# Scores ahead of wh in the routing stage, and constant multiplications in TensorE's pauses

## The diff under test

In each step TensorE does wh of a group one step later, behind att; the scores of that group now come ahead of its wh. ScalarE's order follows: the copy of wh stands ahead of h, and ex = Exp(hp) stands behind the ReLU of the scores instead of ahead of it. TensorE gets 20 multiplications of constants at the start, 5 of 512 columns in each step ahead of the wait for h, into the bank of hT, and 3 of 512 columns in each routing step ahead of the wait for the picks, into the bank of the ranks. The results are overwritten.

```diff
@@ ScalarE
+            def normalize(g, q):
+
+                if group(g):
+                    act.wait_ge(s_nbias, g + 1)
+                    if since(g, 2):
+                        act.wait_ge(s_hT_ps, g - 1)
+                    act.nop(nofuse=True)
+                    for b in range(GB):
+                        last = act.activation(h[:, q, b, :], x1_of(g, b), ACT.Identity, bias=nbias[:, q, b:b + 1],
+                                              scale=rinv[:, q, b:b + 1])
+                    last.then_inc(s_h, 1)
...
-                g, q = s, k % 2
-                if group(g):
-                    act.wait_ge(s_hp, g + 1)
-                    act.activation(ex[:, q, :, :], hp[:, q, :, :], ACT.Exp).then_inc(s_ex, 1)
...
-                    act.copy(wh[:, q, :, :], ps_wh).then_inc(s_wh, 1)
+                if s < 0:
+                    normalize(s + 3, (k + 3) % 2)
...
                     act.activation(e_sc[:, q, :, :], ps_s, ACT.Relu, scale=SLOPE - 1.0).then_inc(s_relu, 1)
+                g, q = s, k % 2
+                if group(g):
+                    act.wait_ge(s_hp, g + 1)
+                    act.activation(ex[:, q, :, :], hp[:, q, :, :], ACT.Exp).then_inc(s_ex, 1)
...
-                g, q = s + 3, (k + 3) % 2
-                if group(g):
-                    act.wait_ge(s_nbias, g + 1)
+                g, q = s + 2, k % 2
+                if group(g):
+                    act.wait_ge(s_wh_ps, g + 1)
                     if since(g, 2):
-                        act.wait_ge(s_hT_ps, g - 1)
...
+                        act.wait_ge(s_att_ps, g - 1)
+                    act.copy(wh[:, q, :, :], ps_wh).then_inc(s_wh, 1)
+                if s >= 0:
+                    normalize(s + 3, (k + 3) % 2)
@@ TensorE
             pe.wait_ge(s_const, 16)
+            for n in range(20):
+                pe.matmul(ps[:, 0, 0:128], ident[:, :], ident[:, :], start=True, stop=True)
             pe.wait_ge(s_w_rows, 16 * 5)
...
+            def keep_clock(scrap, n):
+                for _ in range(n):
+                    pe.matmul(scrap.rearrange("p (b d) -> p b d", b=GB), ident_b[:, :],
+                              mask_b[:, :].unsqueeze(1).to_broadcast([128, GB, 128]), start=True, stop=True)
...
                     last.then_inc(s_att_ps, 1)
+                g, q = s + 2, k % 2
+                if group(g):
+                    pe.wait_ge(s_hT, g + 1)
+                    if since(g, 1):
+                        pe.wait_ge(s_wh, g)
+                    for b in range(GB):
+                        last = pe.matmul(ps_wh[:, b, :], hT[:, q, b, :], w_gnn[:, :], start=True, stop=True)
+                    last.then_inc(s_wh_ps, 1)
                 g, q = s + 3, (k + 3) % 2
                 if group(g):
-                    pe.wait_ge(s_h, g + 1)
                     if since(g, 1):
                         pe.wait_ge(s_hT, g)
+                        keep_clock(ps[:, 0, :], 5)
+                    pe.wait_ge(s_h, g + 1)
                     transposes(ps_hT, h, q).then_inc(s_hT_ps, 1)
...
                 if routes(s, k):
-                    pe.wait_ge(s_seen, j + 1)
-                    pe.wait_ge(s_both, j + 1)
                     if since(j, 1):
                         pe.wait_ge(s_route, j * ROUTE)
                     else:
                         pe.wait_ge(s_cols, 1)
+                    keep_clock(ps[:, 7, :], 3)
+                    pe.wait_ge(s_seen, j + 1)
+                    pe.wait_ge(s_both, j + 1)
...
-                g, q = s + 3, (k + 3) % 2
-                if group(g):
-                    pe.wait_ge(s_hT, g + 1)
-                    if since(g, 1):
-                        pe.wait_ge(s_wh, g)
-                    for b in range(GB):
-                        last = pe.matmul(ps_wh[:, b, :], hT[:, q, b, :], w_gnn[:, :], start=True, stop=True)
-                    last.then_inc(s_wh_ps, 1)
```

More of the change, by code:

```diff
@@ L511, in slot @@
                     act.copy(xnT[:, q, :, :], ps_xT).then_inc(s_xT, 1)
-                g, q = s + 2, k % 2
-                if group(g):
-                    act.wait_ge(s_wh_ps, g + 1)
-                    if since(g, 2):
-                        act.wait_ge(s_att_ps, g - 1)
-                    act.copy(wh[:, q, :, :], ps_wh).then_inc(s_wh, 1)
+                if s < 0:
+                    normalize(s + 3, (k + 3) % 2)
                 g, q = s + 2, k % 2
@@ L536, in slot @@
                     act.copy(hi[:, :, 0:D - 1], xn[:, q, :, 0:D - 1]).then_inc(s_xn_hi, 1)
-                g, q = s + 3, (k + 3) % 2
+                g, q = s + 2, k % 2
                 if group(g):
-                    act.wait_ge(s_nbias, g + 1)
+                    act.wait_ge(s_wh_ps, g + 1)
                     if since(g, 2):
-                        act.wait_ge(s_hT_ps, g - 1)
-                    act.nop(nofuse=True)
-                    for b in range(GB):
-                        last = act.activation(h[:, q, b, :], x1_of(g, b), ACT.Identity, bias=nbias[:, q, b:b + 1],
-                                              scale=rinv[:, q, b:b + 1])
-                    last.then_inc(s_h, 1)
+                        act.wait_ge(s_att_ps, g - 1)
+                    act.copy(wh[:, q, :, :], ps_wh).then_inc(s_wh, 1)
+                if s >= 0:
+                    normalize(s + 3, (k + 3) % 2)
                 g, q = s - 1, (k - 1) % 2
```

## The computation

```python
x = x + gnn(layernorm(x), adj, W, a)
#   Wh = h @ W;  e = leaky_relu(Wh @ a1 + (Wh @ a2)^T), -inf where adj is 0
#   elu(softmax(e) @ Wh)
x = x + ffn(layernorm(x), Wr, br, ln_g, ln_b, W1, b1, W2, b2)
#   logits = x @ Wr + br; the top 2 of 8 experts, their weights by softmax
#   each expert: gelu(xn @ W1 + b1) @ W2 + b2, for the tokens that chose it
```

## Where the time went without the edit

| | before |
|---|---|
| time, median of 3 runs | 881.39 us (879.15 to 883.7) |
| profiled execution, its own time | 879.82 us |
| its span | 878.1 us |
| PE busy, of the span | 665.9 us (76%) |
| VectorE (DVE) busy | 672.7 us (77%) |
| ScalarE (ACT) busy | 553.1 us (63%) |
| mean granted TensorE clock | 0.857 of full |

### Profiler output for the unedited kernel

One profiled execution on the slowest core, in us unless ns is written; L12 is line 12 of the kernel. 1 busy time (PEld: TensorE's weight loads), 2 busy tenths in 40 slices (PEclk: granted clock), 3 DMA queues, 4 the chain that ended last, 5 costly groups with the idle time before them and its releaser, 6 DMA issues.

```text
span 878.1 us, 23335 instructions
## 1 busy us (share of the span) xinstructions
PE 665.9 (76%) x6594; PEld 569.7 (65%) x6595; DVE 672.7 (77%) x2419; ACT 553.1 (63%) x1043; POOL 553.0 (63%) x552
## 2 busy tenths in 40 slices
PE   3777777877777786582899999999999999991000
PEld 2666666666666665420798999999999999981000
DVE  4799989998998998774577777777777777771890
ACT  2788877777777786431677777777777777770000
POOL 1016777777677777775187777777777777776000
PEclk9998888897897888555899999999999999996555
DMA  6744111111111111113364444444444444431999
GB/s 173 224 120 134 53 54 47 54 54 54 48 51 53 50 51 54 52 54 102 57 100 93 95 97 97 97 93 95 100 97 95 94 95 99 101 80 53 421 406 285
DMA packets 172245, 92.93 MB, mean 106 GB/s; under 512 B 121208, under 2 KB 160781, under 8 KB 170144
## 3 DMA queue, kind: packets, MB, share of 16 engines
q1 hardware_dynamic: 138656, 49.81, 23.6%
q0 software_dynamic: 16896, 34.12, 12.4%
q10 hardware_dynamic: 16640, 8.39, 3.2%
HBM read 30.74 MB, written 44.73 MB: 86 GB/s over the span
## 4 chain that ended last, share of the span: by engine, by line
issue 26%; POOL 24%; PE 16%; ACT 14%; DVE 10%; DMA 5%; POOLq 1%; SPq 0%; ACTq 0%; DVEq 0%
POOL y_d L481 21%; ACT arena L544 5%; ACT arena L555 5%; PE ps L1056 4%; PE ps L994 3%; POOL rows_d L471 3%; PE ps L996 3%; PE ps L973 3%; DMA w2h<-y_d 2%; ACT arena L496 1%; DVE x L947 1%; DVE x L949 1%; PE ps L992 1%; DVE st L645 1%; ACT arena L529 1%
## 5 line engine op out<-in xcount | busy, mean ns | idle before, releaser
L481 POOL DMA_INDIRECT y_d<-w_stage,y_idx x272 | 290.5, 1068 | 105.5 <-issue 105.2
L471 POOL DMA_INDIRECT rows_d<-row_out,idx x256 | 256.5, 1002 | 106.2 <-issue 84.1
L581 ACT ACTIVATE arena<-ps 128x1024 f32<-128x1024 f32 x136 | 138.9, 1021 | 102.9 <-PE ps L1093 101.7
L1106 PE MATMUL ps<-w2h,arena 128*128 x2176 | 196.8, 219 | 3.1 <-DVE arena L921 3.1
L1106 PE MATMUL ps<-w2l,arena 128*128 x1088 | 190.8, 219 | 0.0
L1106 PEld LDWEIGHTS ps<-w2h,arena 128*128 128x128 f16 x2176 | 164.0, 98 | 11.2 <-issue 4.1
L921 DVE TENSOR_TENSOR arena<-arena 128x1024 f16<-128x1024 f32 x136 | 161.1, 1223 | 12.7 <-ACT arena L585 12.7
L1091 PE MATMUL ps<-w_stage,w1h 128*128 128x256 f16 x544 | 149.0, 274 | 20.7 <-DMA w_stage<-rows_d 18.8
L1092 PE MATMUL ps<-w_stage,w1h 128*128 128x256 f16 x544 | 149.0, 274 | 0.0
L1093 PE MATMUL ps<-w_stage,w1l 128*128 128x256 f16 x544 | 148.9, 274 | 0.0
L585 ACT CAST arena<-arena 128x1024 f16<-128x1024 f32 x136 | 142.2, 1046 | 8.0
(11 more groups left out here) (170 smaller groups left out, 1197.0 us busy)
## 6 DMA issues: line engine op xcount, KB each, us to landing
x<-in_x_dram SPq DMA_DIRECT2D x16, 512.0 KB, 3.9
out_dram<-x ACTq DMA_DIRECT2D x16, 512.0 KB, 6.1
y_d<-w_stage,y_idx POOLq DMA_INDIRECT x272
w_stage<-in_L_ffn_W_dram SPq DMA_DIRECT2D x16, 256.0 KB, 6.0
rows_d<-row_out,idx POOLq DMA_INDIRECT x256, 2.3
w1h<-y_d SPq DMA_DIRECT2D x4, 1024.0 KB, 7.5
w1l<-y_d SPq DMA_DIRECT2D x4, 1024.0 KB, 7.6
w2h<-y_d SPq DMA_DIRECT2D x4, 1024.0 KB, 7.8
```

Of the source, the lines that this page charges most:

```text
L471: pool.indirect_dma_start(rows_d[:, :], bass.IndirectOffsetOnAxis(ap=idx[:, kg, n:n + 1], axis=0), row_out[:, kg, n % GB, :], None).then_i ...
L481: pool.indirect_dma_start(y_d[:, :], bass.IndirectOffsetOnAxis(ap=y_idx[:, k, c:c + 1], axis=0), yw[:, k % YB, c, :], None, bounds_check=P ...
L581: act.activation(hid(q)[:, v, :], ps_up[:, v, :], ACT.Gelu, scale=1.0 / WS).then_inc(s_gelu, 1)
L1106: last = pe.matmul(ps_y(q)[:, n, :], part(q)[:, c, n * 128:(n + 1) * 128], w[:, v], start=c == 0 and m == 0, stop=c == HC - 1 and m == 2)
```

## Expected

The prediction took VectorE to bound the routing stage, busy about 90%. Per pair +1.6 (Exp) +0.3 (h) -0.7 (add) = +1.2 us, +19 us over 16 pairs, less 6 us: +13 us, so 894 us, range 872 to 908.

## On the chip

Slower: a run takes 3.0% more time than it did.

The changed kernel takes 908.0 us (median of 4 runs, 904.44 to 908.82) against 881.08 us before (median of 4, 879.15 to 883.7): a ratio of 1.0296, 95% interval 1.0257 to 1.0334. The change makes the kernel 26.9 us slower.

A forecast was written before the change was run, and what follows sets the result against it.

The forecast's parts named there:

- VectorE is the limit of the stage: Routing stage, up to about 350 us: VectorE is the main limit, busy 45 of 50 us (about 90%).
- The add behind the ReLU will wait less: VectorE's add after the scores' ReLU: its wait, 6.9 us over 10.5 pairs of steps, goes, saving 0.7 us a pair.
- the 6 us: Long-to-short transitions, where scores ran wholly at half clock: 6 us taken off the forecast time.
- The Exp behind the ReLU makes VectorE wait 1.6 us a pair: Short-to-long transitions: the Exp ends near 209.7 instead of 208.12 us, so VectorE waits about 1.6 us in each.
- the clock would be held: TensorE's scores, with wh moved back: they start near 206.3 us, take about 2.1 us, and the ReLU ends near 209.1.
- The price of the scores at half clock: TensorE's scores in the kernel before, at clock 0.50: about 3.0 us, ending at 211.45 us.
- h waits 0.3 us a pair for the copy of wh: ScalarE's h waits for the wh copy behind att, some 0.3 us, added to each pair of steps.
- The constant multiplications cost nothing: TensorE: the first ones fill a wait for loads, those in each step fit before h is ready; no cost.
- The sum, 894 us: Whole kernel: +1.2 us a pair, +19 us over 16 pairs, less 6 us, gives +13 us and 894 us.

## Afterwards

### Why the prediction was right in direction and too small

The main cause of the 26.9 us: the change makes ScalarE wait, on the loop from nbias over h, hT, the scores and x1 back to nbias, for two results that TensorE delivers late. The Exp that x1 needs was put behind the ReLU of the scores, and the copy of wh, which TensorE now computes behind logits and att, was put ahead of h. With both taken off that loop, and TensorE's new order and multiplications kept, the kernel took 873.98 us instead of 908.0. With only the Exp taken off it took 913.27 us, with only the copy taken off 898.6 us.

The prediction's steps, one by one. The steps of the routing stage go in pairs, a short one and a long one that does the routing; there are 16, and 15 lie between the first and the last ranks.

- **VectorE is the limit of the stage, and what counts is what makes it wait.** Right. Its busy time is the same (672.7 and 672.0 us), and over the 15 pairs its waits grew by 27.7 us and the time by 25.8.
- **The add behind the ReLU will wait less, worth 0.7 us a pair and 6 us more.** The wait did vanish over the 15 pairs, but it was 6.9 us in all, where 11 + 6 = 17 us were taken off. A mean from 10.5 pairs was carried to 16, though the others had no such wait, and the 6 us were for scores at half clock ahead of short steps, on which VectorE had not waited. This is the larger of the two mis-sized terms, 10 us.
- **The Exp behind the ReLU makes VectorE wait 1.6 us a pair, 26 us in all.** The mechanism was right: on the kernel before, this move alone gave 969.27 us. Its size failed: over 15 pairs the wait of x1 went from 4.7 to 36.0 us, 31.3 us more or 2.1 us a pair, where 24 us were forecast for 15 pairs. The step that failed is that the clock would be held, so that the scores take about 2.1 us. They do right behind the ranks of a long step, where x1 does not wait. At the start of a long step, though, where it does, TensorE had paused 1.49 and 0.88 us beyond its constant multiplications, the granted clock went from 1.00 to 0.50, and the scores took 3.7 us. In the two of the 13 waiting pairs in which the clock stayed at 1.00 there, x1 waited 1.3 us; in the other eleven, with scores of 3.2 to 3.8 us, it waited 2.5 to 4.2 us. With the clock held in all 13 the wait would have been some 17 us (13 x 1.3, an estimate), less than the forecast. The price of the scores at half clock was also read as about 3.0 us, from the kernel before; its trace has them from 208.25 to 211.43 us, 3.2 us.
- **h waits 0.3 us a pair for the copy of wh, 5 us in all.** Too small, and treated as a term that adds. In the changed kernel h began 0.7 to 0.8 us behind nbias in the long steps, where it began 0.12 us behind it with the copy at the end of the step: some 0.7 us a pair. Moving the copy to the end gave 9.4 us with the Exp late and 39.3 us with the Exp early, so it is a second cause and not a correction to the first, and adding up single waits did not show it. By which waits the 9.4 us come is not shown: the h that is late there leads to scores behind which x1 did not wait.
- **The constant multiplications cost nothing, and the clock they hold is in the other terms.** They gained 10.8 us in the new order and 881.85 - 866.73 = 15.1 us in the old one, where the clock over 100 to 300 us went from 0.85 to 0.99. That nothing is lost by them was right; their worth in the old order had not been considered, and in the new order they did not hold the clock at the place that counts. What the 20 at the start do by themselves was not measured.
- **The sum, 894 us.** Its range reached to 908, and the median lay at that edge. With the measured terms for 15 pairs in its place it reads 31.3 for the Exp, 3.3 for the two small waits in the routing (which stand where the 5 us of h were put), less 6.9 for the add: 27.7 us instead of 13.

What stays open: with both places mended the kernel is at 873.98 us, 7.2 us above the multiplications alone in the old order. Whether that is TensorE's order of wh or the copy's place at the end of the step was not separated. Nor was the changed kernel run with more multiplications, which would tell what a held clock is worth in it.

With the Exp put back alone, nbias was written at 220.65 us, the copy of wh, which stands ahead of h on ScalarE, waited 3.17 us, and h began only at 223.10. The Trainium skill, PSUM — Partial Sum Buffer, section "Engine vs sequencer instructions", says that "ScalarE/VectorE/GpSimdE queues are strict FIFO", and the trace agrees.

### What to carry to other kernels

- Before an instruction moves in an engine's program, ask what its operand waits for and what stands behind it: a copy of 0.58 us ahead of the wrong neighbour cost up to 39 us, because it brought another engine's lateness onto the loop. How long the copy itself waits is not how late the work behind it becomes: that is read from the start of that work and the end of what it needs.
- A loop can be held at two places, and the longest wait marks only one of them. Undoing the one that shows may gain nothing, as here (913.27 after 908.0); test them together before either is called harmless.
- A change of several parts wants each part timed by itself: here the multiplications by themselves gained 15.1 us, and the new order cost 41.3 us on top of them.

### What the runs showed of the hardware

Short pauses of TensorE were at times followed by the half clock, and pauses of the same length at other times were not. In the changed kernel, behind 5 constant multiplications, pauses of 1.49 and 0.88 us with a transpose of 0.66 us between them stood ahead of the fall from 1.00 to 0.50 at about 222 us. In the same trace pauses of 1.50 and 0.88 us, ahead of the transposes at 103.19 and 104.73 us, were followed by 1.00 until 109 us, as were pauses of 1.14 and 0.88 us ahead of those at 207.68 and 209.22 us. So the length of the pauses alone does not tell whether the clock falls; what does was not tested.

The same 5 and 3 multiplications a step gave 0.99 over 100 to 300 us in the old order and 0.94 in the changed one:

```profile
100.00:300.00 200.00, 152.97 (x999) 113.27 (x997) 167.35 (x887) 144.64 (x404) 138.34 (x140) 0.94 0.15 48
```

In 120 to 340 us TensorE waited for h ahead of its transposes 7.7 us in the old order with the multiplications, and 25.1 us in the changed one.
